# Attention by two steps at a time, late weights prepared in the V stage, Q and K split by VectorE

**Trace summary.** The page is one execution under the profiler, slowest core; times in us unless marked ns, Lnnn a source line. Parts: engine busy times, 40 slices in busy tenths (PEclk is TensorE's granted clock), DMA queues, the critical chain, the costliest instruction groups (busy, mean ns, idle before and its releaser), DMA issues.

```text
span 1890.2 us, 32646 instructions; the slowest of 8 cores (1883.2 to 1890.2 us)
## 1 busy us (share of the span) xinstructions
PE 1777.9 (94%) x11150; PEld 706.3 (37%) x11314; DVE 1132.0 (60%) x1223; ACT 1226.7 (65%) x1329; POOL 130.7 (7%) x137
## 2 busy tenths in 40 slices
PE   4799999999999999999999999999996887999997
PEld 2344443333333333333333333333332232444443
DVE  5454425757576575657657476675756786544544
ACT  3122238888888998889889888988886992111111
POOL 1000101100100110010011001001000000000000
PEclk9899999999999999999999999999997998999999
DMA  6233233123112311411321131131113334313111
GB/s 195 78 101 108 82 84 88 49 36 91 63 46 47 97 57 28 104 48 49 69 72 60 28 102 45 52 71 57 63 28 98 123 84 166 101 52 105 67 45 45
DMA packets 178306, 141.03 MB, mean 75 GB/s; under 512 B 114208, under 2 KB 155296, under 8 KB 178144
## 3 DMA queue, kind: packets, MB, share of 16 engines
q1 hardware_dynamic: 161424, 79.38, 17.1%
q0 software_dynamic: 16000, 58.86, 8.2%
q10 hardware_dynamic: 720, 0.69, 0.1%
HBM read 79.98 MB, written 58.85 MB: 73 GB/s over the span
## 4 chain that ended last, share of the span: by engine, by line
PE 87%; SPq 4%; issue 4%; DMA 2%; DVE 2%; ACT 2%; ACTq 0%; DVEq 0%; POOL 0%; POOLq 0%
PE av L563 22%; PE sc L521 18%; PE fp L475 18%; PE sc L454 9%; PE sc L653 9%; PE fp L672 5%; SPq L352 2%; PE fp L497 2%; SPq L360 2%; PE av L446 2%; PE sc L537 1%; PE sc L544 1%; ACT tb L1067 1%; DMA ws<-wot 1%; DMA tb<-bavd 1%
## 5 line engine op out<-in xcount | busy, mean ns | idle before, releaser
L879 DVE TENSOR_TENSOR ac<-ac,tb 128x1024 f32<-128x1024 f32 x480 | 577.6, 1244 | 360.8 <-ACT tb L1073 360.2
L1067 ACT ACTIVATE tb<-sc,cst 128x1024 f32<-128x1024 f32 x512 | 545.6, 1117 | 148.6 <-PE sc L521 69.5
L1073 ACT ACTIVATE tb<-tb 128x1024 f32<-128x1024 f32 x512 | 513.7, 1061 | 0.0
L563 PE MATMUL av<-tb,vb 128*64 128x512 f32 x2048 | 502.4, 611 | 6.1 <-ACT tb L1073 5.0
L521 PE MATMUL sc<-qb,kb 64*128 64x512 bf16 (+8 forms) x3792 | 401.5, 341 | 27.9 <-ACT tb L1067 27.4
L475 PE MATMUL fp<-xnt,wh 128*128 128x512 bf16 x1419 | 346.3, 381 | 20.6 <-issue 17.6
L521 PEld LDWEIGHTS sc<-qb,kb 64*128 64x128 bf16 x3792 | 151.2, 95 | 347.2 <-issue 246.7
L563 PEld LDWEIGHTS av<-tb,vb 128*64 128x64 f32 x2048 | 125.5, 137 | 251.7 <-issue 249.8
L475 PEld LDWEIGHTS fp<-xnt,wh 128*128 128x128 bf16 x1536 | 132.1, 98 | 201.0 <-issue 70.7
L653 PE MATMUL sc<-xnt,kb 128*128 128x512 bf16 x752 | 168.7, 382 | 1.1 <-issue 0.3
L454 PE MATMUL sc<-kb,xnt 128*128 128x512 bf16 x497 | 132.9, 384 | 2.4 <-ACT xnt L994 1.5
(11 more groups left out here) (87 smaller groups left out, 1008.2 us busy)
## 6 DMA issues: line engine op xcount, KB each, us to landing
banddram<-pt POOLq DMA_DIRECT2D x32, 1024.0 KB, 5.0
bl<-banddram SPq DMA_DIRECT2D x576, 32.0 KB, 2.5
tb<-x SPq DMA_DIRECT2D x32, 512.0 KB, 3.5
cl<-banddram SPq DMA_DIRECT2D x576, 2.0 KB, 1.9
ws<-wat SPq DMA_DIRECT2D x16, 512.0 KB, 8.1
vb<-vdram SPq DMA_DIRECT2D x8, 1024.0 KB, 6.2
ws<-wft SPq DMA_DIRECT2D x16, 512.0 KB, 3.6
out<-vb POOLq DMA_DIRECT2D x16, 512.0 KB, 2.9
```

The costliest lines, as they stand in the source:

```text
L563: mm = e.matmul(AV[hh * 64:hh * 64 + 64, b * 512:b * 512 + 512], VB[:, vo:vo + 64], TB[:, to:to + 512], start=(c == 0), stop=(c == 15), ti ...
L879: e.tensor_tensor(acc, acc, tt, ALU.add).then_inc(v_add, 1)
L1067: e.activation(out=TB[:, to:to + 1024], in_=SC[g % 2][:, 0:1024], func=AF.Relu, bias=cc(SNB), scale=1.0).then_inc(a_re, 1)
L1073: e.activation(out=TB[:, to:to + 1024], in_=TB[:, to:to + 1024], func=AF.Square).then_inc(a_t, 1)
```

**Old kernel.**

- time, 3 runs: median 1889.67 us (1889.51 to 2071.48)
- profiled execution: time 1891.74 us, span 1890.2 us (cores 1883.2 to 1890.2), clock 0.981
- PE / PEld busy: 1777.9 us (94%) / 706.3 us (37%)
- DVE / ACT / POOL busy: 1132.0 us (60%) / 1226.7 us (65%) / 130.7 us (7%)
- chain that ended last, by engine: PE 87%; SP queue 4%; issue 4%; DMA 2%; DVE 2%; ACT 2%
- chain, PE by line: context L563 22%, scores L521 18%, projection L475 18%, corrections L537 and L544 2%
- clip L1067 / square L1073: 1117 / 1061 ns for one 128x1024 block, 512 of each
- PE in 0 to 100 us: busy 64.6 us
- PE in 700 to 1000 us: busy 295.4 us, ACT 261.7, DVE 191.5
- PE in 1300 to 1460 us: busy 142.7 us, granted clock 0.94

**Reference program.**

```python
qkv = (layernorm(x) @ Wa.T + ba)                 # 16 heads of 64
scores = q @ k.T + einsum(q, rel_emb[clip(kpos - qpos, -16, 16) + 16])
t = relu(scores / 8 + sn_bias) ** 2
ctx = (t / (t.sum(-1) + 1e-8)) @ v
x = x + ctx @ Wo.T + bo
scale = max(mean(|W|), 1e-5)
w = clip(round(W / scale), -1, 1) * scale
x = x + layernorm(x) @ w.T
```

**Patch.**

- Attention goes by turns of two steps: scores and corrections of an odd step, twelve matmuls of the projection (half a block), scores and corrections of the even step after it, then the four context groups of both steps. In the last pair the projection is absent, as before.
- The corrections of a step follow both of its score blocks instead of each one. The corner correction writes all 128 rows with a zero-padded operand instead of 32 rows with its own tile position. Each score bank has its own semaphore.
- The output and FFN weights are loaded and prepared while the V tiles run, and written to DRAM (`wprep`); in the second step of the last pair three DMAs bring them back, 6 MB in all.
- The first two layernorms are interleaved, the identity has its own semaphore, and the transposes of tile t+1 stand inside V tile t.
- VectorE makes the high parts of Q, K and of their weights, and of the context, which ScalarE made before. The order of the last contexts and the first output tiles is changed.

```diff
@@ sync_program
+        def load_item(n):
+            if n < 2:
+                e.wait_ge(v_w, n + 1)
+            else:
+                e.wait_ge(v_pr, n - 1)
+            src = wot_d if 8 <= n < 16 else wft_d
+            e.dma_start(out=WS[:, n % 2 * 1024:n % 2 * 1024 + 1024],
+                        in_=src[n % 8 * 128:(n % 8 + 1) * 128, :]).then_inc(c_ws[n % 2], 16)
...
+            if p == NPAIR - 1 and ls == 1:
+                e.wait_ge(p_f, u_k(p, 3) + 1)
+                e.wait_ge(g_w[0], 16 * 8)
+                for part in range(3):
+                    e.dma_start(out=X[:, part * 8192:part * 8192 + 8192],
+                                in_=wp_d[:, part * 8192:part * 8192 + 8192]
+                                ).then_inc(c_wp, 16)
...
@@ tensor_program
+                if dc == 4 and t + 1 < NT:
+                    transposes(t + 1, v_lo, a_tc, v_tc, p_t, AVB, t + 1)
...
+            if b not in near(ls):
+                mm.then_inc(p_sc[b], 1)
...
+        def differences(s):
+            p, ls = s // 32, s % 32
+            h, c = ls // 16, ls % 16
+            for b in near(ls):
+                q0 = 1024 * h + 512 * b
+                bank = SC[b]
+                main, corner = windows(h, c, b)
                 n = p * NBL + BINDEX[(h, c)]
                 e.wait_ge(c_b[n % 4], 128 * (n // 4 + 1))
+                if main:
+                    for blk in range(2):
+                        w0 = 128 * c - 16 + 64 * blk
+                        s0, s1 = max(main[0], w0), min(main[1], w0 + 64)
+                        if s1 <= s0:
+                            continue
+                        for hh in range(2):
+                            bo = n % 4 * 512 + (hh * 2 + blk) * 128
+                            mm = e.matmul(
+                                bank[:, hh * 512 + s0 - q0:hh * 512 + s1 - q0],
+                                BL[:, bo:bo + 128], IDB[:, 192 + s0 - w0:192 + s1 - w0],
+                                start=False, stop=True, skip_group_check=True)
+                if corner:
                     for hh in range(2):
+                        i0 = 128 + hh * 32 + corner[0] - (128 * c + 112)
                         mm = e.matmul(
+                            bank[:, hh * 512 + corner[0] - q0:hh * 512 + corner[1] - q0],
+                            CL[:, n % 4 * 128:n % 4 * 128 + 128],
+                            IDB[:, i0:i0 + corner[1] - corner[0]],
                             start=False, stop=True, skip_group_check=True)
+                mm.then_inc(p_sc[b], 1)
...
+        transposes(0, v_lo, a_tc, v_tc, p_t, AVB, 0)
+        transposes(1, v_lo, a_tc, v_tc, p_t, AVB1, 0)
...
-        for s in range(NSTEP + 2):
...
-                scores(p, h, c, 0)
-                scores(p, h, c, 1)
...
-                proj(w % 2, 0 if w < 4 else 2048, w % 4, 6 * r, 6 * r + 6)
...
-                context(2 * s - 2)
-                context(2 * s - 1)
...
+        def between(s):
             p, ls = s // 32, s % 32
+            if p == NPAIR - 1:
+                return
+            w = ls // 4
+            base = u_base(p)
+            if ls == 1:
+                e.wait_ge(v_w, w_q(p + 1))
+            if ls == 17:
+                e.wait_ge(v_w, w_k(p + 1))
+            if ls % 4 == 1:
+                e.wait_ge(v_f, (base + 1 if p >= 1 else 11, base + 2, u_p(p + 1, 0) + 1,
+                                u_p(p + 1, 1) + 1, base + 10, u_p(p + 1, 3) + 1,
+                                u_k(p + 1, 0) + 1, u_k(p + 1, 1) + 1)[w])
+            m0 = 0 if ls % 4 == 1 else 12
+            proj(w % 2, 0 if w < 4 else 2048, w % 4, m0, m0 + 12)
+            if ls in (5, 9, 13, 17):
+                i = ls // 4 - 1
+                e.wait_ge(v_f, u_p(p + 1, i))
+                band(p + 1, i)
+            if p == 0 and ls == 1:
+                e.wait_ge(v_f, 10)
+                band(0, 3)
+        scores(0, 0)
+        scores(0, 1)
+        differences(0)
+        for s in range(1, NSTEP, 2):
+            if s == 1:
+                between(s)
+            scores(s, 0)
+            scores(s, 1)
+            differences(s)
+            if s > 1:
+                between(s)
+            if s + 1 < NSTEP:
+                scores(s + 1, 0)
+                scores(s + 1, 1)
+                differences(s + 1)
+                for g in range(2 * s - 2, 2 * s + 2):
+                    context(g)
+                if (s + 1) % 16 == 0:
+                    row_sum((s + 1) // 16 - 1, 0)
+                    row_sum((s + 1) // 16 - 1, 1)
...
+        context(NG - 4)
+        context(NG - 3)
         wo_tile(0)
+        context(NG - 2)
+        context(NG - 1)
+        row_sum(15, 0)
+        row_sum(15, 1)
         wo_tile(1)
...
@@ vector_program
+        def split_q(p, i):
             fo = b_q(p, i) * 512
             o = p % 2 * 4096 + i * 512
-            e.wait_ge(a_f, n_q(p, i) + 1)
+            e.wait_ge(p_f, u_q(p, i) + 1)
+            e.tensor_scalar(QB[:, o:o + 512], FP[:, fo:fo + 512], cc(BQ8 + p), None,
+                            ALU.add).then_inc(v_q, 1)
+            e.wait_ge(v_q, 2 * i + 1 if p == 0 else 8 * p + i + 1)
...
+        e.wait_ge(c_id, 16)
         e.tensor_copy(out=IDB[:], in_=IDS[:, 0:256]).then_inc(v_set, 1)
-        first_norm(1)
+        for t in range(2):
+            e.wait_ge(c_x[t], 16)
+            statistics(x_in(t), t, v_l0[t], 0)
+        for t in range(2):
+            normalize(x_in(t), x_normed(t), t, v_l0[t], a_sd, 0)
+        low_tile(x_normed(0), 0, a_hi, v_lo)
+        low_tile(x_normed(1), 1, a_hi, v_lo)
+        low_wv(0)
         copy_low(0)
-        low_wv(0)
         copy_low(1)
-        for dc in range(1, NDC):
+        low_wv(1)
+        low_wv(2)
+        low_wv(3)
+        first_norm(2)
...
+        def prepare(n):
+            ws = WS[:, n % 2 * 1024:n % 2 * 1024 + 1024]
+            out = stage(n)
+            e.wait_ge(c_ws[n % 2], 16 * (n // 2 + 1))
+            if n < 8:
+                e.tensor_reduce(cc(RED + n), ws, AXX, ALU.add,
+                                apply_absolute_value=True).then_inc(v_pr, 1)
+                if n == 7:
+                    e.wait_ge(v_pr, 8)
+                    e.tensor_reduce(cc(ACC), cc(RED, 8), AXX, ALU.add).then_inc(v_fa, 1)
+            elif n < 16:
+                e.wait_ge(a_wo, n - 7)
+                e.tensor_tensor(out[:, 1024:2048], ws, out[:, 0:1024],
+                                ALU.subtract).then_inc(v_pr, 1)
+            else:
+                e.wait_ge(g_w[n % 2], 16 * ((n - 8) // 2))
+                if n == 16:
+                    e.wait_ge(v_fs, 3)
+                e.tensor_scalar(out[:, 1024:2048], ws, cc(NTHR), None,
+                                ALU.is_lt).then_inc(v_fg, 1)
+                e.wait_ge(v_fg, n - 15)
+                e.scalar_tensor_tensor(out[:, 0:1024], ws, cc(THR), out[:, 1024:2048],
+                                       ALU.is_gt, ALU.subtract).then_inc(v_pr, 1)
...
@@ scalar_program
-        def high_q(p, i):
-            fo = b_q(p, i) * 512
-            o = p % 2 * 4096 + i * 512
-            e.wait_ge(p_f, u_q(p, i) + 1)
-            e.activation(out=QB[:, o:o + 512], in_=FP[:, fo:fo + 512],
-                         func=AF.Identity, bias=cc(BQ8 + p), scale=1.0).then_inc(a_f, 1)
...
-                if n is not None and n < 8:
-                    e.wait_ge(c_wo[n % 2], 16 * (n // 2 + 1))
-                    e.activation(out=X[:, WOH + n * 1024:WOH + n * 1024 + 1024],
-                                 in_=WS[:, n % 2 * 1024:n % 2 * 1024 + 1024],
-                                 func=AF.Identity).then_inc(a_wo, 1)
+                if ls in (5, 9, 13, 17):
+                    high_band(p + 1, ls // 4 - 1)
...
@@ gpsimd_program
+            for n in items(t):
+                if n >= 8:
+                    e.wait_ge(v_pr, n + 1)
+                if 8 <= n < 16:
+                    e.dma_start(
+                        out=bass.AP(wp_d.tensor, (n - 8) * 1024,
+                                    [[24576, NP], [8192, 2], [1, 1024]]),
+                        in_=stage(n)[:, 0:2048].rearrange("p (a b) -> p a b", a=2)
+                    ).then_inc(g_w[n % 2], 16)
+                elif n >= 16:
+                    e.dma_start(out=wp_d[:, n * 1024:n * 1024 + 1024],
+                                in_=stage(n)[:, 0:1024]).then_inc(g_w[n % 2], 16)
...
```

More of the change, by code:

```diff
@@ L145, in b_p, with near, first_block @@
     return u_p(p, i) % 2 if p == 0 else i % 2
+def near(ls):
+    return [b for b in range(2) if any(windows(ls // 16, ls % 16, b))]
+def first_block(ls):
+    return 1 if near(ls) == [0] else 0
 def build():
@@ L165, in build @@
     cl_d = nc.dram_tensor("ctxlo", [D, S], BF16, kind="Internal").ap()
+    wp_d = nc.dram_tensor("wprep", [NP, 24576], BF16, kind="Internal").ap()
     es = contextlib.ExitStack()
@@ L229, in build @@
     v_set = sem("v_set")
+    v_l0 = [sem("v_l00"), sem("v_l01")]
     v_ln = sem("v_ln")
+    v_q = sem("v_q")
     v_lo = sem("v_lo")
```

(138 more changed lines are left out.)

317 lines of the change are left out of this document (122 added, 195 removed).

**Forecast.** TensorE was taken to bound the kernel in seven of eight head pairs. Start 14, turns 27, corrections 20, last pair 15 and tail order 3 summed to 79 us, giving 1811 us, range 1785 to 1848.

**Outcome.** Run time went down by 3.7%.

The kernel after takes 1821.68 us in the median against 1889.83 us before: a ratio of 0.9634, with an interval of 0.9612 to 0.9656, so 68 us or 3.7% faster. Forecast were 1811 us. In some executions one die ran at a lower clock: they count in the medians but not in the ratios, and where half of a kernel's executions or more were such, the time given is that of the others.

A forecast was written before the change was run, and what follows sets the result against it.

The forecast's parts named there:

- Turns: Attention steps: two steps have four changes of matmul kind instead of six, 0.12 us a step over 224 steps, 27 us.
- Corrections: Score corrections, 0.37 us a step: beside the projection they save 0.1 us in 18 steps of a pair, 20 us in all.
- The start: Before the first V matmul: interleaved layernorms bring it from 28.83 to near 18 us; with transposes inside V tiles, 14 us.
- Preparing weights beside the V tiles: V tiles: preparing the weights there should hide in VectorE's idle half; no cost was put in the sum.
- the way to the other side: VectorE and load queue stall V tiles by some 2 us each, band loads wait for all 6 MB: 1870 us.
- The last pair: Last head pair: 25 us to win where weights were prepared, less 10 us for the 6 MB load, leaves 15 us.
- a charge of 10 us for the big load in it: Last pair: the 6 MB fetched in one go share the band loads' queue and hold one back, 10 us.
- The gross saving: Last pair, before the load's charge: clip starts 7.6 us apart against about 4.2 us of ScalarE's work, some eight steps, 25 us.
- The new order at the tail: End of attention: the changed order of the last contexts and first output tiles gives 3 us.

**Why the prediction was right in its sum, and where it was not.**

**The main cause.** The kernel became 68 us faster (1889.83 to 1821.68 us) above all because TensorE changes less often from one kind of matmul to another: 48.9 us of it lie in the 13 steady halves of pairs, 81.2 us each before and 77.4 after. With one step at a time and the corrections behind each score block again, and all else as after, those halves took 1055.7 us in sum, as before the change (1055.5), against 1006.6 after. The Trainium skill, on its page TensorEngine Tiling (Array Packing), section Key Properties, states a mechanism: "Changing tiling mode (not just tile) drains the TensorE". The trace agrees: scores run as 64*128 tiles, contexts as 128*64, the projection as 128*128, the old corner correction as 128*32, and two steps' contexts in one block take 3.59 us where two blocks took 2 times 1.87, so 0.15 us for the change spared. That the price is a drain, and not another cost of the change, no run here shows. That ScalarE was freed of the high parts of Q and K gave nothing by itself: in the kernel with both put back it was as free as after the change (busy 1144.8 us, after 1148.2, before 1226.7). Whether the regrouping would have gained as much with ScalarE's old load was not run.

**Turns, forecast at 27 us.** The forecast took 0.12 us for a change of kind and four changes in place of six in two steps. With one step at a time again, and the corrections left at their new place, the time rose by 18 us to 1839.6, and the halves by 18.6 us; on top of the corrections at their old place the turns are worth 24.1 us. Two plain steps fell from 9.34 to 9.08 us, 0.13 us a step. The mechanism and the price were right. That the turns alone gave less has to do with what the two parts share: in a turn half of the corrections stand ahead of contexts, where they cost 0.26 us, and not ahead of the projection, where they cost 0.18.

**Corrections, forecast at 20 us.** The term was too small. A saving of 0.1 us a step was put down, but a correction of the first block also cut the scores in two, and the corner's own tile shape cost a change. With the corrections alone put back behind each score block the halves took 25.0 us more and the kernel 20 us more (1841.29 us); with one step at a time the new place was worth 30.5 us. A step's corrections ahead of the projection fell from 0.37 to 0.18 us. Together the two terms, 47 us forecast for 14 halves, came to 49 in the 13 steady ones.

**The start, forecast at 14 us.** Right in size: the first V matmul moved from 28.83 to 19.89 us (near 18 was forecast), and by the first matmul of the first pair's projection, at 72.1 us in place of 87.4, 15.3 us had been won. No run separates the interleaved layernorms from the transposes inside the V tiles.

**Preparing weights beside the V tiles "should hide in VectorE's idle half".** This step failed, a cost that the sum put at nothing: from the first projection to the first score the slowest core lost 8.0 us (184.8 in place of 176.8), and the others 2.8 us or more. Room on VectorE was not the limit. The 1 MB band store stood ahead of the small stores in GpSimd's queue, one of them took 14.66 us, ScalarE waited for the staging buffer, and TensorE waited 3.9 us and then ran at the low clock (24 matmuls took 8.08 us in place of 5.18). With the small stores ahead of the band store the stage was back at its old 176.9 us, and the kernel took 1816.11 us. The forecast named a stall of the V tiles only as the way to the other side, and by VectorE and the load queue, not by the stores. The first half of the first pair lost 1.9 us more; its waits of 3.6, 2.1 and 2.5 us (for VectorE's weights, a clip and V), against one of 2.6 before, were not tested.

**The last pair, forecast at 15 us, a charge of 10 us for the big load in it.** The charge was right: on the slowest core a correction waited 9.8 us (4.6 to 9.8 on the eight cores) for a band that had been queued behind 6 MB. In 24 pieces the load cost no such wait and the half took 66.6 us in place of 78.5. The Trainium skill says, on its page DMA: Bandwidth & Descriptors, section Queues, rings and completion order, that each DMA engine takes the descriptors of a ring in order. The trace fits, as the load of the band was issued on the same queue behind the 6 MB; why that issue itself took 12.25 us, against 2.53 us otherwise, is not shown.

The gross saving, put at 25 us, was too small. With the last contexts back ahead of the first output tile, pair and tail entry took 168.7 us against 198.3 before: 30 us less, with a wait of 6.9 us for the band still in it. Of these 30 us, 13 are idle time of TensorE (41.1 us before, 28.3 in that kernel) and 17 its busy time (157.3 and 140.3). An estimate from the 3.8 us that a steady half gained gives the fewer changes of kind 7 to 8 of the 17; they were forecast for the other seven pairs only. The clock is the likely rest: it was 0.88 in the mean over this stretch before and 0.96 in that kernel, which the forecast left out. Two windows of the kernel before (us; busy (instructions) of TensorE, its weight loads, VectorE, ScalarE and GpSimd; granted clock, share of the DMA engines, GB/s):

```profile
1420.00:1440.00 20.00, 10.35 (x66) 3.67 (x66) 12.85 (x10) 11.95 (x13) 1.07 (x2) 0.73 0.39 106
1440.00:1460.00 20.00, 14.11 (x90) 5.72 (x92) 10.76 (x9) 14.56 (x15) 0.00 (x0) 0.76 0.49 116
```

**The new order at the tail, forecast to give 3 us.** This step failed in its sign: with the last contexts and row sums back ahead of the first output tile the kernel took 1810.88 us, 11 us less. Before the change TensorE waited 11.1 us there for the last squares and sums, but in the otherwise changed kernel only 1.4 us of that wait were left to fill; which part of the change took the rest away, no run separates. To fill them, the output tile (10.3 us) delays by ten the row sums, from which a chain of 22 us on VectorE leads to the first second layernorm; TensorE then stood 9.7 us and began again at the low clock.

So the total was missed by only 11 us because errors offset each other, and that is in part luck: the last pair gave some 15 us more than forecast, the V stage took 8 us that were not in the sum, and the tail's order took 9 where it was to give 3. The rest of the tail was 3.8 us longer, most of it by the clock: its first tile took 19.8 us in place of 18.2, at a granted clock of 0.91, behind the wait of 9.7 us, and the last block of the FFN 8.75 us in place of 7.07, at 0.83 in place of 1.00.

**What to carry to other kernels.**

Where TensorE is bound, count the changes of kind and tile shape in its program, not only the columns: here each cost 0.12 to 0.15 us, and regrouping the same matmuls gave 4.6% inside the loop without any engine's share of busy time showing it. Work that is moved into an idle engine brings its transfers along, so look at what stands ahead of them and behind them in the same queue. Before an instruction block is moved ahead to fill a wait, compare that wait with the chain that starts behind the block: here filling 1.4 us cost 11.

**What the runs showed of the hardware.**

A long wait of TensorE was paid twice in these traces. After 9.8 us of idling the next four context groups took 5.59 us in place of 3.65, at a granted clock that averaged 0.74 over 20 us (between the levels of 1.2 and 2.4 GHz); after 3.9 us a block of 24 matmuls took 8.08 us in place of 5.18. And two small matmuls between others of their own shape are nearly free: 0.05 us for the two corner matmuls ahead of the projection, 1045.48 to 1045.53 in the kernel with single steps, where a change of shape behind them, to the contexts or away from a tile of 128*32, made it 0.14 to 0.15 us.
